# Three quads per thought step, a reordered last chunk, and values of two quads scaled together

## The diff under test

Three things. (1) A step of the thought is spread over three quads instead of two; the scaling of the norm (TM) and the turn of the hidden rows (TG) become steps of their own, and the last step runs over into chunk 5. Its epilogue, preparation and finals are placed anew. (2) In the last chunk the quads of the last two stages are interleaved, so that tiles 0 and 1 are complete four quads before the end; their output projection, norm and gate are made within the chunk, all finals of "S" 2, "S" 3 and "E" 6 too, and behind the last quad stand two tiles, worked one by one. The last stage's q has a buffer of its own, and its projections come earlier. (3) The values of two quads go side by side into one bank and are turned, inverted and scaled by one instruction each.

```diff
+PROJECT_LAST = {NCH * GROUPS - 3: {(0, "A"): (1, 1), (0, "B"): (1, 2), (1, "A"): (1, 3), (2, "A"): (2, "K"), (2, "B"): (2, 0), (3, "A"): (2, 1), (3, "B"): (2, 2)},
+                NCH * GROUPS - 2: {(0, "A"): (1, 3)}}
+WHERE = [(quad // 4, quad % 4) for quad in range(NCH * 16 - 8)]
+for m in (0, 2):
+    for stage in (NCH * GROUPS - 2, NCH * GROUPS - 1):
+        WHERE += [(stage, m), (stage, m + 1)]
...
-OWN_LAST = {(15, "A"): ["OT0"], (15, "C"): ["OP0", "BN0"]}
-
-THOUGHT = [("TX", 0, (5, "A")), ("TN", 0, (5, "C")), ("TA", 0, (6, "B"))]
-for n in range(STEPS):
-    THOUGHT += [("TT", n, (7 + 2 * n, "A")), ("TH", n, (7 + 2 * n, "B")), ("TD", n, (8 + 2 * n, "A")), ("TS", n, (8 + 2 * n, "B"))]
-THOUGHT += [("TU", 0, (15, "A")), ("TB0", 0, (15, "B")), ("TB1", 0, (15, "C"))]
...
+PREPARE_THOUGHT = {(3, "A"): ["XT0"], (6, "C"): ["XT1"], (8, "B"): ["V0"], (9, "C"): ["V1"]}
 OWN = {(15, "C"): ["OT0"]}
+OWN_LAST = {(12, "B"): ["OT0"], (13, "A"): ["OP0"], (13, "C"): ["BN0"], (14, "B"): ["NM0"], (15, "A"): ["X1T0"], (15, "B"): ["G0"]}
+
+
+THOUGHT = [("TX", 0, (5, "A")), ("TM", 0, (5, "C")), ("TN", 0, (6, "A")), ("TA", 0, (6, "B")), ("TM", 1, (7, "A"))]
+for n in range(STEPS - 1):
+    THOUGHT += [("TT", n, (7 + 3 * n, "B")), ("TH", n, (8 + 3 * n, "A")), ("TG", n, (8 + 3 * n, "B")), ("TD", n, (9 + 3 * n, "A")),
+                ("TS", n, (9 + 3 * n, "B")), ("TM", n + 2, (10 + 3 * n, "A"))]
+THOUGHT += [("TT", 3, (16, "C")), ("TH", 3, (17, "A")), ("TG", 3, (17, "B")), ("TD", 3, (18, "B")), ("TS", 3, (19, "A")), ("TU", 0, (19, "B")),
+            ("TB0", 0, (20, "A")), ("TB1", 0, (20, "B"))]
...
+FINAL_SHIFT = {"S": 4, "E": 3}
...
             def values(quad):
...
-                if quad > 0:
-                    pe.wait_ge(o_turned, quad)
-                else:
+                if quad == 0:
                     pe.wait_ge(const_set, 1)
+                elif quad % 2 == 0:
+                    pe.wait_ge(o_turned, quad // 2)
+                at = quad % 2 * P
...
+            def normalize(pair):
+
+                stage, m = WHERE[2 * pair]
+                g = stage % GROUPS
+                dve.wait_ge(pv_done, 2 * pair + 2)
+                v.transpose(o_turn[:].rearrange("p q h e -> p (q h e)"), pv_ps[:, 0:2 * P]).then_inc(o_turned, 1)
+                dve.wait_ge(o_turned, pair + 1)
+                v.reciprocal(rcp[:], o_turn[:, :, :, DV]).then_inc(rcp_done, 1)
+                dve.wait_ge(rcp_done, pair + 1)
+                v.tensor_tensor(o_sb[:, m:m + 2, g * REP * DV:(g + 1) * REP * DV].rearrange("p q (h d) -> p q h d", d=DV), o_turn[:, :, :, 0:DV],
+                                rcp[:, :, :, None].broadcast_to([P, 2, REP, DV]), ALU.mult).then_inc(o_ready, 1)
...
+            for t in (2, 3):
+                low(t - 1, t, pj[t % 2])
+            final("FA0", "tail", *E7)
+            for t in (2, 3):
+                dve.wait_ge(e_done, t - 1)
+                link(v.tensor_tensor(y[:, t, :], s_ps[t % 2][:, 0:D], y[:, t, :], ALU.add))
+                known(0, t, y)
+            for t in (2, 3):
+                if t == 2:
+                    dve.wait_ge(f_sum, 2 * 6 + 2)
+                    dve.wait_ge(f_beta, 2 * 6 + 2)
+                norm(0, t, x1, y).then_inc(e_x1, 1)
+            for t in (2, 3):
+                low(t + 1, t, pt_ps[t % 2])
+            final("FB0", "tail", *E7)
+            for t in (2, 3):
+                dve.wait_ge(e_done, t + 1)
+                v.tensor_tensor(z[:, t, :], pj[t % 2][:, 0:D], gate_b, ALU.add).then_inc(e_z, 1)
+            dve.wait_ge(e_x1, 2)
+            gated(2)
+            scaled(2)
+            gated(3)
+            scaled(3)
+            final("FG0", "tail", *E7)
+            summed(2)
+            summed(3)
+            final("FD0", "tail", *E7)
+            for t in (2, 3):
+                norm(2, t, y, f2).then_inc(e_out, 1)
```

More of the change, by code:

```diff
@@ L96 @@
 FIRST = [("XT0", 0), ("XT1", 0), ("XTE", 0), ("V0", 0), ("V1", 0)]
[L97 to L100, removed]
+E7 = LAST_ARGS["E7"]
 def kind_of(it):
-    return ["first", "store", "store", "store", "thought", "final", "final", "last"][it]
+    return ["first", "store", "store", "store", "thought", "behind", "final", "last"][it]
 def plan(it):
@@ L116, in plan @@
     else:
-        for at, names in (EPILOGUE_THOUGHT if kind == "thought" else EPILOGUE).items():
+        for at, names in {"thought": EPILOGUE_THOUGHT, "behind": EPILOGUE_BEHIND}.get(kind, EPILOGUE).items():
             add(at, names, it - 1)
-    if kind == "thought":
-        for name, n, at in THOUGHT:
-            add(at, [name], n)
+    if kind in ("thought", "behind"):
+        for name, n, (q, place) in THOUGHT:
+            if q // 16 == it - NSTORE:
+                add((q % 16, place), [name], n)
     if kind != "last":
-        for at, names in PREPARE.items():
+        for at, names in (PREPARE_THOUGHT if kind == "thought" else PREPARE).items():
             if names != ["XTE"] or it + 1 < BARE_CHUNK:
                 add(at, names, it + 1)
[L126 to L134, removed]
-    if kind == "last":
[L136 to L142, removed]
+    for of in (it - 1, it):
+        if NSTORE < of < NCH - 1:
+            for src, arg in (("S", ("S", of - 5, (of - 5) * 2)), ("E", ("E", of - 1, (of - 5) * 2 + 1))):
+                for (q, place), name in FINAL_AT[src].items():
+                    q += FINAL_SHIFT[src] if of == NSTORE + 1 else 0
+                    if q // 16 == it - of:
+                        add((q % 16, place), [name], arg)
+    if kind == "last":
+        for final, arg in LAST_ARGS.items():
+            for at, name in FINAL_LAST[final].items():
+                add(at, [name], arg)
     for at, names in (OWN_LAST if kind == "last" else OWN).items():
@@ L255, in build @@
         tst, tmv, trs = sb("tst", [BATCH, 6]), sb("tmv", [BATCH, 2]), sb("trs", [BATCH, 2])
+        e_stats = rope_sb[:, 0, 0:36].rearrange("p (n t s) -> p n t s", n=3, t=2)
+        e_mv, e_root = (rope_sb[:, 0, 36 + 12 * n:48 + 12 * n].rearrange("p (n t s) -> p n t s", n=3, t=2) for n in range(2))
         t_t, fold = sb("t_t", [P, KT, BATCH]), sb("fold", [P, BATCH])
@@ L435, in _ @@
                             sp.dma_start(*later[q]).then_inc(ffn_loaded, 16)
-                        if kind == "thought" and at == (3, "B"):
+                        if kind == "thought" and at == (4, "A"):
                             tail_rows()
@@ L459, in _ @@
                             load_xs(0, q - 12)
-                        if kind in ("final", "last") and at == (11, "A"):
+                        if NSTORE < it < NCH - 1 and at == ((15, "A") if kind == "behind" else (11, "A")):
                             output(it - 5, (it - 5) * 2)
-                        if kind in ("final", "last") and at in ((12, "B"), (13, "B")):
+                        if NSTORE < it < NCH - 1 and at in ((12, "B"), (13, "B")):
                             load_xs(it - 4, q - 12)
-                        if it > NSTORE + 1 and at == (2, "C"):
+                        if kind == "last" and at in ((3, "B"), (4, "B")):
+                            load_xs(3, q - 3)
+                        if kind == "last" and at == (8, "C"):
+                            output(2, 4)
+                        if kind == "last" and at == (13, "C"):
+                            output(3, 5)
+                        if it > NSTORE + 1 and at == ((4, "A") if it == NSTORE + 2 else (2, "C")):
                             output(it - 2, (it - 6) * 2 + 1)
-                        if kind == "last" and at == (15, "C"):
-                            output(it - 1, (it - 5) * 2 + 1)
                         job = job_at(it, q, place)
@@ L503, in scores @@
             def scores(quad):
-                it, g, m = quad // 16, quad // 4 % 4, quad % 4
-                stage = quad // 4
+                stage, m = WHERE[quad]
+                it, g = quad // 16, stage % GROUPS
+                q_of = q_last if stage == NCH * GROUPS - 1 else q_sb[:, stage % 2]
                 if m == 0:
                     pe.wait_ge(rope_add, first_job(stage + 1))
-                if m in (0, 2):
-                    pe.wait_ge(k_ready, 2 * stage + m // 2 + 1)
+                if quad % 2 == 0:
+                    pe.wait_ge(k_ready, quad // 2 + 1)
                 if quad >= 2:
@@ L513, in scores @@
                 for u in range(QUADS):
-                    b = 4 * m + u
-                    mm(bank[:, u * KEYS:(u + 1) * KEYS], q_sb[:, stage % 2, b, :, :].rearrange("p h n -> p (h n)"),
-                       k_sb[:, b, :, :].rearrange("p s n -> p (s n)"), start=(u == 0), stop=False)
+                    mm(bank[:, u * KEYS:(u + 1) * KEYS], q_of[:, 4 * m + u, :, :].rearrange("p h n -> p (h n)"),
+                       k_sb[:, 4 * (quad % 4) + u, :, :].rearrange("p s n -> p (s n)"), start=(u == 0), stop=False)
                 if m == 0:
@@ L534, in values @@
             def values(quad):
```

(136 more changed lines are left out.)

62 lines of the change are left out of this document (34 added, 28 removed), and 6 rows, old and new, of the table FINAL_LAST.

## The computation

```python
q, k, v = x @ wq, x @ wk, x @ wv     # 16 heads, 4 kv heads; dqk 128, dv 16
q, k = rope(q), rope(k)
# allowed keys: band of 64 behind each row, and the first 32
out = softmax(q k^T / sqrt(128) + mask) v @ wo
x = layernorm(x + out)
x_norm = layer_norm(x) * in_gamma + in_beta
thought = x_norm[:, -1, :] @ agg_w + agg_b          # 4 rows, one per batch
for _ in range(4):
    t = layer_norm(thought) * pn_gamma + pn_beta
    t = gelu(t @ d1_w + d1_b)                       # 256 -> 1024
    thought = thought + (t @ d2_w + d2_b)           # 1024 -> 256
broadcast = (thought @ bc_w + bc_b)[:, None, :]
gate = sigmoid(x @ gate_w + gate_b)
out = layer_norm(x + gate * broadcast) * out_gamma + out_beta
x = layernorm(x + out)
```

## Where the time went without the edit

| | |
|---|---|
| median of 3 runs | 712.79 us (709.43 to 715.8) |
| profiled execution | 708.67 us, span 706.9 us |
| PE, DVE, ACT, POOL busy | 86%, 75%, 55%, 49% of the span |
| chain that ended last | PE 54%, DVE 24%, issue 7%, ACT 7%, DMA 4%, POOL 3% |
| 110 to 195 us: PE, DVE busy, clock | 83.70, 68.35 of 85 us, 1.00 |
| 455 to 540 us: PE, DVE busy, clock | 79.39, 76.64 of 85 us, 1.00 |
| 625 to 665 us: PE, DVE busy, clock | 28.56, 32.44 of 40 us, 0.87 |

### One profiled run, no edit

The page is one execution under the profiler, slowest core; times in us unless marked ns, Lnnn a source line. Parts: engine busy times, 40 slices in busy tenths (PEclk is TensorE's granted clock), DMA queues, the critical chain, the costliest instruction groups (busy, mean ns, idle before and its releaser), DMA issues.

```text
span 706.9 us, 13601 instructions
## 1 busy us (share of the span) xinstructions
PE 610.2 (86%) x4608; PEld 487.5 (69%) x4640; DVE 531.0 (75%) x1151; ACT 387.5 (55%) x968; POOL 343.5 (49%) x460
## 2 busy tenths in 40 slices
PE   5687999999999999999977878988998999786651
PEld 4566788878888888877755556776786776665541
DVE  4475778877887788767856665988898889897655
ACT  2244655655566556655634554466666575756632
POOL 1355354433443344325422222676687567758553
PEclk9898999999999999999989999999999999998765
DMA  5654565555443453446322243233743354343000
GB/s 159 165 135 114 137 154 131 153 155 145 109 108 95 107 124 95 115 132 128 74 66 60 46 110 81 66 85 90 174 104 94 90 133 106 94 100 105 31 27 32
DMA packets 73185, 74.75 MB, mean 106 GB/s; under 512 B 29335, under 2 KB 52122, under 8 KB 73118
## 3 DMA queue, kind: packets, MB, share of 16 engines
q1 hardware_dynamic: 73118, 73.90, 41.9%
HBM read 23.52 MB, written 7.61 MB: 44 GB/s over the span
## 4 chain that ended last, share of the span: by engine, by line
PE 54%; DVE 24%; issue 7%; ACT 7%; DMA 4%; POOL 3%; SPq 1%; another core or an unknown queue 0%; ACTq 0%; DVEq 0%; POOLq 0%
PE pj L482 23%; PE s_ps L515 10%; DVE rope_p L660 8%; PE misc L482 5%; PE pt_ps L531 5%; PE pv_ps L544 4%; DMA rope_s<-rope_p 3%; DVE neg_max L664 3%; ACT d_w L911 2%; DVE fstats L680 2%; POOL q_sb L1040 2%; ACT prob L888 1%; PE misc L590 1%; DVE o_turn L671 1%; DVE o_sb L675 1%
## 5 line engine op out<-in xcount | busy, mean ns | idle before, releaser
L1040 POOL TENSOR_TENSOR q_sb<-rope_p,rope_s 128x512 f32<-128x512 f32 x128 | 167.1, 1307 | 209.2 <-DMA rope_s<-rope_p 139.4
L660 DVE TENSOR_TENSOR rope_p<-pj,rope_sb 128x1024 f32<-128x1024 f32 (+1 forms) x176 | 200.7, 1140 | 73.8 <-PE pj L482 62.8
L888 ACT ACTIVATE prob<-s_ps,neg_max 128x128 f32<-128x128 f32 x512 | 146.7, 373 | 64.1 <-DVE neg_max L664 63.3
L482 PE MATMUL pj<-x_hi,w_hi 128*128 128x512 f32 (+1 forms) x352 | 150.2, 427 | 7.5 <-POOL w_lo L1101 3.6
L515 PE MATMUL s_ps<-k_sb,q_sb 128*128 128x128 f32 x1024 | 143.9, 285 | 6.6 <-issue 4.2
L896 ACT COPY prob_t<-pt_ps 128x512 f32<-128x512 f32 x128 | 75.1, 587 | 133.5 <-PE pt_ps L531 132.9
L515 PEld LDWEIGHTS s_ps<-k_sb,q_sb 128*128 128x128 f32 x1024 | 131.3, 197 | 17.5 <-issue 11.7
L482 PE MATMUL pj<-x_lo,w_hi 128*128 128x512 f32 (+1 forms) x352 | 135.0, 384 | 0.0
L482 PE MATMUL pj<-x_hi,w_lo 128*128 128x512 f32 (+1 forms) x352 | 134.9, 383 | 0.0
L664 DVE TENSOR_REDUCE neg_max<-s_ps 128x4 f32<-128x512 f32 x128 | 87.0, 680 | 14.5 <-remote 7.6
L482 PEld LDWEIGHTS pj<-x_hi,w_hi 128*128 128x128 f32 x352 | 68.3, 194 | 25.8 <-issue 9.5
(11 more groups left out here) (130 smaller groups left out, 804.0 us busy)
## 6 DMA issues: line engine op xcount, KB each, us to landing
rope_s<-rope_p SPq DMA_DIRECT2D x288, 128.0 KB, 2.3
v_sb<-v_dram SPq DMA_DIRECT2D x32, 136.0 KB, 3.0
x_in<-x_steps SPq DMA_DIRECT2D x16, 256.0 KB, 3.1
y<-x_steps SPq DMA_DIRECT2D x16, 256.0 KB, 3.0
out<-d_w SPq DMA_DIRECT2D x16, 256.0 KB, 2.5
rope_s<-rope_p SPq DMA_DIRECT2D x32, 80.0 KB, 2.1
rope_s<-rope_p SPq DMA_DIRECT2D x32, 72.0 KB, 2.1
d_w<-d_t SPq DMA_DIRECT2D x8, 256.0 KB
```

Of the source, the lines that this page charges most:

```text
L482: last = mm(o, w(a, k), x(b, k), start=(k == 0 and n == 0), stop=(k == KT - 1 and n == 2))
L660: v.tensor_tensor(rope_p[:, job % RB, :, 0:n], bank[:, None, 0:n].broadcast_to([P, 2, n]), rope_sb[:, :, lo:hi], ALU.mult).then_inc(rope_m ...
L888: last = sc.activation(prob[:, quad % 2, u, :], s_ps[quad % 2][:, u * KEYS:(u + 1) * KEYS], ACT.Exp, bias=neg_max[:, quad % 4, u:u + 1], s ...
L1040: gp.tensor_tensor(dst, c, s, ALU.add).then_inc(rope_add, 1)
```

## Measured

New time over old: 0.9719, so faster.

The changed kernel took 691.24 us (median of 4, 689.24 to 697.73) beside 712.18 us for the kernel before: ratio 0.9719, interval 0.9641 to 0.9797. On another chip it took 695.13 us beside 715.2 us, ratio 0.9724, interval 0.9673 to 0.9775. The forecast was 698 us. The profiled execution took 690.83 us, span 689.0 us. A ratio counts only fast executions: one that lies over 1.5% above the fastest of its own kernel is slow and is left out.

What follows compares the result with a forecast made beforehand. TensorE was taken to set the pace in the middle chunks, so gains come only where it idles. From 712.8 us: minus 7 (thought), 3 (pairs) and 7 (end), plus 2 back, gives 697.8, say 698 us; range 688 to 708.

Steps and rivals of the forecast that it cites:

- Where TensorE is full, fewer VectorE instructions buy nothing.: Middle chunks, 195 to 280 us: TensorE busy 84.10 of 85 us at full clock, so cutting VectorE instructions gains nothing there.
- The thought, 7 us: From 365 to 455 us, 12.75 us of TensorE idle: three quads per step should fill roughly 7 us, clock included.
- The wait of 3.2 us in four: Within 365 to 455 us: four TensorE waits totalling 3.2 us, read as waits on the new rows of a two-quad chain.
- Pairs, 3 us: Finals, 540 to 625 us: turning and scaling two quads together saves 32 us of VectorE, but shortens the kernel about 3 us.
- The end, 7 us won and 2 us back: After the last quad: two tiles instead of four, tail 25 us instead of 32; crowded late stages and quads return 2 us.
- The rival: Last eight quads at half clock, 1.5 us more each, longer thought pushing finals into last chunk: about 722 us; slower 0.08.

## Looking back

### Why it came out so

The forecast, 698 us with a range of 688 to 708, held, and so did the direction. That it came so near is in part luck: the gain was forecast as 15 us and measured as 20.9, with one term far too small, one too large, and one that had the right size for half of the reason. The measured 2.8% has two main causes of about equal weight. The first is the new placing of the thought: taken out of the changed kernel it costs 8.8 us (3 to 15 by the intervals). The second is the values of two quads turned and scaled together (the pairs): taken out, they cost 10.8 us (5 to 17). Added one after another to the kernel before, the pairs bring 1.0% (ratio 0.9899), the last chunk 0.5% more (0.9847, less than the noise of two such ratios) and the thought 1.2% more (0.9724).

- *"Where TensorE is full, fewer VectorE instructions buy nothing."* Nearly, but not quite. In thirteen early stages (3 to 15), most of them in windows with TensorE busy 84 of 85 us, the pairs won 1.7 us when they were the only change (234.05 to 232.35), and lost 2.9 when they were taken out of the changed kernel.
- *The thought, 7 us, because three quads give TensorE work while the chain runs.* Size right, reason only half. Over the nine stages in which the thought and what was moved with it lie, the same matmuls took 202.03 us with two quads per step and 194.05 with the change. The half of the reason that failed: with three quads per step, but the norm's scaling and the turn of the hidden rows left directly at their neighbours, the kernel took 699.55 us, no better than with two quads (699.74 us), and those nine stages 202.41 us. TensorE then waited 6.2 us for the turn, with the change 0.7. With two quads and the steps apart the nine stages took 204.28 us in the one trace; its times (ratio 0.9775) leave open how much that is worth. The wait of 3.2 us in four, which the prediction took for one on the new rows, was this wait for the turn (in the kernel before, L709 is the transpose of the hidden rows). An engine with an ordered list that has to wait for another holds everything behind it, so the step that waits has to stand later than its input, and there must be other work between: the change does both. The Trainium skill says of this in "PSUM — Partial Sum Buffer", section "Engine vs sequencer instructions", that "ScalarE/VectorE/GpSimdE queues are strict FIFO"; by the waits just told the trace agrees.
- *Pairs, 3 us.* This is the term that was mis-sized: 7.2 us alone (3.4 to 11) and 10.8 us beside the rest. The saving by width was right: 0.49 us per pair by the medians, 0.5 forecast. Two things were missing. Some scaling products take up to 1.3 us for a median of 0.23 and end just behind an instruction of GpSimd, as if held by it; of half as many, fewer are held (12 instead of 35), and VectorE's busy time fell by 38.7 us, not 32. And the stretches where VectorE matters were drawn too narrowly: of the 10.8 us, the traces place 2.9 in the early stages, 2.2 in stages 17 to 24, 2.4 in stages 25 to 27 and 3 to 7 in the last four (89.90 us without pairs, 82.89 and 86.81 with them in two traces).
- *The end, 7 us won and 2 us back.* Too large, about half was measured: 4.2 us won behind the last values (32.64 to 28.4 us; forecast 25), and 1.9 to 3.7 us back ahead of them. A count of four rounds of work halved overstated it, since what remains is a chain of short instructions through four engines. The last chunk alone is worth nothing that can be measured (714.32 us beside 715.2 us, ratio 0.9971, 0.9933 to 1.0009).
- *The rival, finals pushed into the last chunk at half clock, 722 us.* It didn't happen as such, but its seed did: the finals moved behind the thought made one stage 7.5 us longer (26.07 instead of 18.54 us). The stores of the output, moved away, were not its cause (stage 26.36 us, 692.21 us in all); ScalarE's wait for GpSimd in a final is what the trace shows, and the placement wasn't tried by itself.

### What to carry to other kernels

Where a small chain runs beside a stream of big work, put every step that waits for another engine a place of its own, later than its input, and give it enough other work between; here neither of the two alone brought a gain that could be shown, though the spacing was tried only with the finals moved behind it. Before leaving alone the instructions of an engine that is "not the bottleneck", look at the stages, not at the average: its instructions stand in the lists between others' inputs, and halving some of them was worth 1.0 to 1.5% here at 75% busy. Look at the median and the maximum of a group, not at its mean alone: they tell width from waiting. And cut a trace at marks that both kernels have, over stretches that hold the same work, since one stage can return nearly half of what four others won.

### What the runs showed of the hardware

- VectorE's transpose took 307 ns for 128x128 and 440 ns for 128x256: 1.04 ns for each further element of a partition, and about 174 ns that don't depend on width (worked out from these two widths). The Trainium skill, "Vector Engine (DVE) Microarchitecture Reference", section "5.2 Measured stream behaviour on trn2", gives 1.0417 ns per column for one- and two-source operations, which the rows confirm, and some 75 ns fixed after overlap for instructions back to back; the transposes here, each behind a semaphore, show more.
- VectorE's products of the values took 226 ns by the median, but 35 of 128 took 0.5 to 1.3 us, and each of these ended 0.07 to 0.09 us behind the end of a GpSimd instruction. At double width it was 292 ns, and 12 of 64 held. That GpSimd holds them is read from these times; 15 of the 93 short products ran beside the same addition unhindered, and no run took GpSimd's work away.
- A short hole cost twice, in both places looked at. After 3.7 us idle in 8 us, TensorE's granted clock fell to 0.50, the lower of its two levels (1.2 GHz), and with the wait ahead of it the stage became 5.0 us longer. After 3.3 us idle in 4 us the next 4 us ran at 0.60 on average, in the stage that took 7.5 us longer.
- The start of the kernel varies by itself: with the same order of work in stages 0 to 15, stage 0 took 20.0 us in one trace and 26.2 us in another, where windows of it show clocks down to 0.50.
